# A masked graph attention layer on eight cores: h made beside the loading of x, single mask units, other places for b, D, E and rho

**Profiler page.** How to read it: one execution, slowest core, us unless ns; L and a number is a source line. 1 busy time by engine, 2 the same in 40 slices (tenths; PEclk the granted TensorE clock), 3 DMA queues, 4 the chain that set the end, 5 groups by cost and what they waited for, 6 DMA issues and landing times.

```text
span 232.6 us, 4612 instructions; the slowest of 8 cores (227.8 to 232.6 us)
## 1 busy us (share of the span) xinstructions
PE 198.1 (85%) x1623; PEld 129.7 (56%) x1623; DVE 186.5 (80%) x423; ACT 154.5 (66%) x318; POOL 140.3 (60%) x198
## 2 busy tenths in 40 slices
PE   7687519989996679999999998999999999999900
PEld 6013419856633545655656664655566668888800
DVE  2003969999994869998999989999999579999560
ACT  2021959885557779899999968979999627800020
POOL 1025844999893439879998854859878457900000
PEclk9799956979997557999999999999999999999965
DMA  3999999968759963765573445554700002000100
GB/s 64 313 308 149 161 159 150 142 115 138 128 81 166 160 112 43 135 125 97 100 135 48 85 82 96 90 93 63 117 4 1 0 4 90 0 0 4 67 8 28
DMA packets 6799, 22.47 MB, mean 97 GB/s; under 512 B 1008, under 2 KB 1520, under 8 KB 6768
## 3 DMA queue, kind: packets, MB, share of 16 engines
q0 software_dynamic: 4608, 16.78, 44.4%
q1 hardware_dynamic: 2160, 5.31, 7.3%
HBM read 38.34 MB, written 0.52 MB: 167 GB/s over the span
## 4 chain that ended last, share of the span: by engine, by line
PE 63%; DMA 10%; POOL 8%; DVE 6%; issue 4%; ACT 4%; SPq 2%; DVEq 0%; ACTq 0%
PE acc_ps L1256 46%; DMA mask<-in_adjT 6%; DMA q_sb<-in_xT 5%; PE stat_ps L1201 4%; PE stat_ps L1209 4%; PE acc_ps L1135 4%; ACT branch L631 3%; PE tau_ps L1216 2%; POOL mask L470 2%; DVE q_sb L839 2%; POOL hD L508 2%; POOL q_sb L530 2%; DVE q_sb L850 1%; POOL q_sb L526 1%; SPq L434 1%
## 5 line engine op out<-in xcount | busy, mean ns | idle before, releaser
L1256 PE MATMUL acc_ps<-q_sb,hD 128*128 128x384 f32 (+1 forms) x384 | 123.3, 468 | 2.8 <-DVE q_sb L850 2.1
L631 ACT ACTIVATE branch<-q_sb,b_steep 128x384 bf16<-128x384 f32 (+1 forms) x178 | 94.5, 567 | 20.0 <-DVE q_sb L839 9.9
L839 DVE SCALAR_TENSOR_TENSOR q_sb<-rho_ps,b_col,mask 128x384 f32<-128x384 f32 (+1 forms) x186 | 95.8, 560 | 1.8 <-PE acc_ps L1256 1.3
L517 POOL TENSOR_TENSOR q_sb<-q_sb,above 128x384 f32<-128x384 f32 (+1 forms) x90 | 79.9, 902 | 25.8 <-ACT above L670 24.4
L1256 PEld LDWEIGHTS acc_ps<-q_sb,hD 128*128 128x128 f32 x384 | 70.2, 192 | 36.4 <-POOL q_sb L517 7.8
L670 ACT ACTIVATE above<-tau_row,E_steep 128x384 bf16<-128x384 f32 (+1 forms) x90 | 51.8, 584 | 1.3 <-POOL q_sb L517 0.4
L1201 PEld LDWEIGHTS stat_ps<-mask_parts,mask 128*128 128x128 bf16 x512 | 29.2, 98 | 34.5 <-issue 18.5
L1201 PE MATMUL stat_ps<-mask_parts,mask 128*128 128x7 bf16 (+1 forms) x512 | 32.2, 168 | 14.2 <-DVE branch_parts L789 7.6
L850 DVE SCALAR_TENSOR_TENSOR q_sb<-tau_ps,E_even,q_sb 128x256 f32<-128x256 f32 (+1 forms) x72 | 34.2, 517 | 3.7 <-ACT tau_row L639 3.7
L470 POOL DMA_DIRECT2D mask<-in_adjT x32 | 22.5, 713 | 23.0 <-DMA q_sb<-in_xT 14.8
L1209 PE MATMUL stat_ps<-branch_parts,branch 128*128 128x6 bf16 x470 | 29.1, 166 | 0.0
(11 more groups left out here) (125 smaller groups left out, 112.3 us busy)
## 6 DMA issues: line engine op xcount, KB each, us to landing
mask<-in_adjT POOLq DMA_DIRECT2D x16, 384.0 KB, 7.2
mask<-in_adjT POOLq DMA_DIRECT2D x8, 768.0 KB, 8.2
q_sb<-in_xT SPq DMA_DIRECT2D x8, 512.0 KB, 9.7
mask<-in_adjT POOLq DMA_DIRECT2D x8, 512.0 KB, 6.0
q_sb<-in_x_own SPq DMA_DIRECT2D x1, 512.0 KB, 3.4
out_dram<-q_sb SPq DMA_DIRECT2D x2, 192.0 KB, 2.3
out_dram<-q_sb SPq DMA_DIRECT2D x1, 128.0 KB, 2.5
W_sb<-in_W SPq DMA_DIRECT2D x1, 64.0 KB, 2.0
```

The lines of the kernel that those rows point to most:

```text
L517: nc.gpsimd.tensor_tensor(place, place, above[:, m % NB, 0:WIDTHS[c]], ALU.mult)\
L631: nc.scalar.activation(branch[:, n % NV, 0:WIDTHS[c]], weights_of(c, j)[0], ACT.Sigmoid, bias=b_steep[:, j:j + 1], scale=STEEP).then_inc(b ...
L839: nc.vector.scalar_tensor_tensor(out=place, in0=rho_ps[c % 2][:, 0:WIDTHS[c]], scalar=b_col[:, j:j + 1], in1=mask_of(c, j), op0=ALU.max, o ...
L1256: nc.tensor.matmul(acc_ps[c % 2][:, 0:WIDTHS[c]], hD[:, j, :], weights_of(c, j)[0], start=(j == 0), stop=(j == NT - 1)).then_inc(mm_done, 1)
```

**Starting point.**

| | before |
|---|---|
| time, median of 3 runs | 235.43 us (234.68 to 247.54) |
| the profiled execution | 234.52 us, span 232.6 us |
| first row sum on TensorE | at 33.97 us |
| first product on TensorE | at 84.47 us |
| last product's end | at about 221 us |
| TensorE busy, 0 to 16 us / 16 to 24 us | 11.34 us / 6.42 us |
| 24 to 31.3 us: PE, DVE, POOL busy | 2.35, 5.03, 6.58 us |
| 40 to 60 us: PE, DVE, ACT, POOL busy, granted clock | 18.38, 20.00, 14.13, 19.40 us, 0.91 |
| 60 to 84 us: the same | 18.47, 17.34, 15.79, 13.74 us, 0.77 |
| TensorE busy from 84 to 221 us (137 us) | 134.63 us |
| a h group (8 matmuls), the one at 54.78 us in the chain | 1.00 us |
| VectorE idle for the second unit of the first mask pair | 2.23 us, to 31.29 us |

**Task.**

```python
h = x @ W                                     # x 8192 x 128, W 128 x 128
e = leaky_relu((h @ a_src)[:, None] + (h @ a_dst)[None, :], 0.2)
valid = (adj > 0) & (h.sum(axis=1) != 0)[None, :]
att = where(valid, softmax(where(valid, e, -1e9), axis=1), 0)
L, top = valid.sum(axis=1), att.max(axis=1)
attention = where(att >= 1e-4, att, 0) * L[:, None]
attention = where((top > 1e-4)[:, None], attention, 0)
out = layernorm(x + elu(h + attention @ h))   # over the 128 features
```

**Patch.** Four of the 16 h groups are made by TensorE between the blocks of x's rows, as x lands, and five more after K's transposes; the other seven follow in the loop over chunk 0. They now use two banks, and the rows two others. A mask is made for each unit on its own, not for pairs. POOL makes x_col, D and E; rho's row is ahead of b and D on ScalarE. b_steep is scaled by a number just above 1, so that the branch is 1 or 0, never a half; its columns are then D and -E, without the factor 2 (`branch_parts` has 7 columns with a zero one, the sums lie in `stat[:, :, 0:3]`). Four tiles of chunk 0's weights are POOL's, where there were six. The lead is ten tiles, where it was eight, and the turns and places after it are shifted.

```diff
@@ -52,15 +52,16 @@
     NGX = N // GW
     NM, NV, NB = 8, 8, 4
-    KEPT_TURNS = ((6 * "DPPDPPDPPP")[:58] + 6 * "D", 10 * "DPDPP" + "DPDP" + 6 * "D" + "PDPD",
+    KEPT_TURNS = ((6 * "DPPDPPDPPP")[:58] + "DDDPDP", 11 * "DPDPP" + "DDDDPDPDP",
                   8 * "DPDPD" + 24 * "D")
-    LEAD = 8
+    LEAD = 10
     LEAD_GAIN = (64, 12)
     SUMS_AFTER = 3
     TAU_AFTER = 8
-    TAU_AT = (63, 60)
-    THRESHOLD_AT = (58, 54)
-    ODD_AFTER = (8, 62, 58)
+    TAU_AT = (62, 59)
+    THRESHOLD_AT = (59, 56)
+    SUMS_AT = (58, 55)
+    ODD_AFTER = (8, 61, 58)
     LOAD_AFTER = 7
     OVER_LEAD = 2
     OUT_AT = 3
@@ -69,14 +70,17 @@
     DIRECT = tuple(range(26, 54, 2))
     DIRECT_COPY_AT, DIRECT_TURN_AT = 59, 62
-    POOLED = (15, 23, 31, 39, 47, 55)
+    POOLED = (19, 31, 43, 55)
     POOL_LEAD = 5
     RHO_AT = 10
     SPREAD_AT = 8
+    LEAST_AT, EVEN_AT = 1, 3
     REST_AT = {"negatives": (16, 18), "elu": (44, 48), "moments": (46, 50), "normalised": (56, 60)}
     GATED_AT = ((1, 24), (2, 18))
     MASK_LEAD = 2
+    H_ROWS = (1, 1, 1, 0)
+    H_TURN, H_SPREAD = 1, 5
     PARTS_AT = 6
     GROUP = 4
     HB = 4
...
@@ -84,10 +88,13 @@
     QUADS = 4
     NQ = NH // QUADS
     ROWS = 32 * (QUADS - 1) + 3
-    NHB = 3
+    NHB = 2
+    H_FIRST = sum(H_ROWS) + H_TURN
+    H_HEAD = H_FIRST + H_SPREAD
     ALPHA, THR, EPS = 0.2, 1e-4, 1e-5
     STEEP = float(2 ** 115)
     STEEPER = float(2 ** 126)
+    JUST_ABOVE = 1 + 2.0 ** -23
     TINY = 1e-30
...
@@ -166,7 +171,8 @@
         rho_ps = [bank(f"rho_ps{i}") for i in range(2)]
         tau_ps = [bank("tau_ps"), rho_ps[1]]
         o_ps = bank("o_ps")
-        h_ps = [acc_ps[0], acc_ps[1], o_ps]
+        h_ps = [acc_ps[0], acc_ps[1]]
+        rows_ps = [o_ps, rho_ps[1]]
         s_ps, k_ps = rho_ps, tau_ps[0]
         cols_ps = [stat_ps[1], stat_ps[0], rho_ps[0], rho_ps[1]]
         SK = 8
...
@@ -484,17 +490,26 @@
             for n in range(loaded):
                 load(n)
+            pool.wait_ge(cols_copied, NQ)
+            pool.wait_ge(K_ready, 1)
+            nc.gpsimd.tensor_scalar(x_col[:, 0, :], s_col[:, 0:NR], K_sb[:, 0:1], 0.0, ALU.add, ALU.max)\
+              .then_inc(x_col_link, 1)
+            pool.wait_ge(x_col_link, 1)
+            nc.gpsimd.tensor_scalar(x_col[:, 1, :], x_col[:, 0, :], 80.0, None, ALU.min)\
+              .then_inc(x_col_link, 1)
+            pool.wait_ge(valid_ready, 1)
+            pool.wait_ge(D_ready, 1)
+            nc.gpsimd.tensor_tensor(D_col, D_raw[:, :], valid[:, :], ALU.mult).then_inc(D_valid, 1)
             pool.wait_ge(b_ready, 1)
-            nc.gpsimd.tensor_scalar(b_steep[:, :], b_col[:, :], -STEEP, None, ALU.mult)\
+            nc.gpsimd.tensor_scalar(b_steep[:, :], b_col[:, :], JUST_ABOVE, -STEEP, ALU.mult, ALU.mult)\
               .then_inc(steep_ready, 1)
             pool.wait_ge(D_valid, 1)
-
-            nc.gpsimd.tensor_scalar(minus_D[:, :], D_col, -1.0, None, ALU.mult).then_inc(D_split, 1)
-            three_parts(nc.gpsimd, pool, minus_D[:, :], 1, D_split)
+            nc.gpsimd.tensor_tensor(E_col[:, :], D_col, b_col[:, :], ALU.mult).then_inc(E_ready, 1)
             pool.wait_ge(E_ready, 1)
-            nc.gpsimd.tensor_scalar(twice_E[:, :], E_col[:, :], 2.0, None, ALU.mult).then_inc(E_split, 1)
-            three_parts(nc.gpsimd, pool, twice_E[:, :], 4, E_split)
-            nc.gpsimd.tensor_copy(column(mask_parts, 0), valid[:, :]).then_inc(valid_copied, 1)
+            three_parts(nc.gpsimd, pool, E_col[:, :], mask_parts, 4, 2, E_split)
+            nc.gpsimd.tensor_copy(column(mask_parts, 3), valid[:, :]).then_inc(valid_copied, 1)
+            pool.wait_ge(D_valid, 1)
+            three_parts(nc.gpsimd, pool, D_col, branch_parts, 0, 0, D_split)
             pool.wait_ge(E_even_ready, 1)
             nc.gpsimd.tensor_scalar(E_steep[:, :], E_even[:, :], STEEPER, None, ALU.mult)\
...
@@ -586,22 +601,34 @@
                                h_ps[g % NHB][:, :]).then_inc(h_copied, 1)
+            copied = 0
             for g in range(NQ):
                 act.wait_ge(rows_done, g + 1)
-                nc.scalar.copy(sd_rows[:, g * 512:(g + 1) * 512], h_ps[g % NHB][0:ROWS, :])\
+                nc.scalar.copy(sd_rows[:, g * 512:(g + 1) * 512], rows_ps[g % 2][0:ROWS, :])\
                   .then_inc(rows_copied, 1)
-            act.wait_ge(d_low_ready, 1)
-            nc.scalar.activation(b_col[:, :], d_low[:, :], ACT.Exp, scale=1 - ALPHA).then_inc(b_ready, 1)
-            nc.scalar.activation(D_raw[:, :], d_low[:, :], ACT.Exp, scale=ALPHA).then_inc(D_ready, 1)
-
+                for _ in range(H_ROWS[g]):
+                    h_copy(copied)
+                    copied += 1
+            for _ in range(H_TURN):
+                h_copy(copied)
+                copied += 1
             act.wait_ge(K_ready, 2)
             act.wait_ge(s_spread, 1)
             nc.scalar.activation(rho_row[:, 0:W0], rho_ps[0][:, 0:W0], ACT.Exp, bias=K_sb[:, 1:2],
                                  scale=ALPHA - 1).then_inc(rho_raw, 1)
+            act.wait_ge(d_low_ready, 1)
+            nc.scalar.activation(b_col[:, :], d_low[:, :], ACT.Exp, scale=1 - ALPHA).then_inc(b_ready, 1)
+            nc.scalar.activation(D_raw[:, :], d_low[:, :], ACT.Exp, scale=ALPHA).then_inc(D_ready, 1)
+            h_copy(copied)
+            copied += 1
             act.wait_ge(s_spread, 3)
+            nc.scalar.activation(rho_row[:, W0 + 512:R], stat_ps[0][:, 0:R - W0 - 512], ACT.Relu,
+                                 bias=K_sb[:, 0:1]).then_inc(rho_link, 1)
             nc.scalar.activation(rho_row[:, W0:W0 + 512], rho_ps[1][:, :], ACT.Relu, bias=K_sb[:, 0:1])\
               .then_inc(rho_link, 1)
+            h_copy(copied)
+            copied += 1
             act.wait_ge(rho_link, 2)
             nc.scalar.activation(rho_row[:, W0:R], rho_row[:, W0:R], ACT.Exp,
                                  scale=ALPHA - 1).then_inc(rho_rows_ready, 1)
@@ -672,8 +699,9 @@
                   .then_inc(above_ready, 1)
             for j in range(NT):
-                if j % 3 == 1 and j // 3 < NH:
-                    h_copy(j // 3)
+                if copied < H_HEAD or copied < NH and j >= 4 + 2 * (copied - H_HEAD):
+                    h_copy(copied)
+                    copied += 1
                 if not is_direct(0, j):
                     branches(0, j)
                 if j == DIRECT_COPY_AT:
...
@@ -741,52 +769,35 @@
                 last.then_inc(cols_copied, 1)
             dve.wait_ge(cols_copied, NQ)
             nc.vector.tensor_reduce(d_most[:, :], d_col, AX.X, ALU.max).then_inc(most_ready, 1)
+            nc.vector.tensor_scalar(valid[:, :], sum_col, 0.0, None, ALU.not_equal)\
+              .then_inc(valid_ready, 1)
             dve.wait_ge(most_spread, 1)
             nc.vector.tensor_reduce(K_sb[:, 0:1], k_ps[:, 2 * P:3 * P], AX.X, ALU.max)\
               .then_inc(K_ready, 1)
             dve.wait_ge(K_ready, 1)
+            nc.vector.tensor_scalar(K_sb[:, 1:2], K_sb[:, 0:1], ALPHA - 1, None, ALU.mult)\
+              .then_inc(K_ready, 1)
             nc.vector.tensor_scalar(d_low[:, :], d_col, K_sb[:, 0:1], None, ALU.subtract)\
               .then_inc(d_low_ready, 1)
-            nc.vector.tensor_scalar(K_sb[:, 1:2], K_sb[:, 0:1], ALPHA - 1, None, ALU.mult)\
-              .then_inc(K_ready, 1)
-
-            nc.vector.tensor_scalar(valid[:, :], sum_col, 0.0, None, ALU.not_equal)\
-              .then_inc(valid_ready, 1)
-            dve.wait_ge(d_low_ready, 1)
-            nc.vector.tensor_reduce(d_least[:, :], d_low[:, :], AX.X, ALU.min).then_inc(least_ready, 1)
-            dve.wait_ge(K_ready, 2)
-            nc.vector.tensor_scalar(x_col[:, 0, :], s_col[:, 0:NR], K_sb[:, 0:1], 0.0, ALU.add, ALU.max)\
-              .then_inc(x_col_link, 1)
-            dve.wait_ge(valid_ready, 1)
-            dve.wait_ge(D_ready, 1)
-            nc.vector.tensor_tensor(D_col, D_raw[:, :], valid[:, :], ALU.mult).then_inc(D_valid, 1)
-            dve.wait_ge(x_col_link, 1)
-            nc.vector.tensor_scalar(x_col[:, 1, :], x_col[:, 0, :], 80.0, None, ALU.min)\
-              .then_inc(x_col_link, 1)
-
-            dve.wait_ge(s_spread, 2)
-            nc.vector.tensor_scalar(rho_row[:, W0 + 512:R], stat_ps[0][:, 0:R - W0 - 512], K_sb[:, 0:1], 0.0,
-                                    ALU.add, ALU.max).then_inc(rho_link, 1)
-            dve.wait_ge(D_valid, 1)
-            dve.wait_ge(b_ready, 1)
-            nc.vector.tensor_tensor(E_col[:, :], D_col, b_col[:, :], ALU.mult).then_inc(E_ready, 1)
-
             dve.wait_ge(rho_raw, 1)
             nc.vector.tensor_scalar(rho_ps[0][:, 0:W0], rho_row[:, 0:W0], 1.0, None,
                                     ALU.min).then_inc(rho0_ready, 1)
-
-            dve.wait_ge(E_ready, 1)
-            nc.vector.tensor_scalar(E_even[:, :].bitcast(i32), E_col[:, :].bitcast(i32), -2, None,
-                                    ALU.bitwise_and).then_inc(E_even_ready, 1)
-
-            def twice_parts():
-
```

(116 more changed lines are left out.)

**Outcome.** The kernel now needs 3.9% more time.

The changed kernel takes 244.23 us (median of 4 runs, 243.59 to 245.16). The kernel before took 235.43 us by the median quoted ahead; of its three runs there, 234.68 and 235.43 us are compared. Against these two the ratio is 1.039, with a 95% interval of 1.032 to 1.046: slower by 3.9%. In some runs some of the cores get a lower clock, whatever the kernel, and such runs are left out of all comparisons, medians and counts of runs from here on.

The account below looks back on a forecast made before the run. TensorE was taken to bound the kernel from 84.5 us on, so only the front could shorten: some 4 us from VectorE's sum plus at most 0.5 us from smoother turns, 235.4 - 4.4 = 231.0 us, range 228.0 to 234.6 us.

Parts of the forecast that it names:

- at most 0.5 us more from smoother turns with a lead of ten: Engines' turns under the longer lead: raising it to ten tiles was to gain at most 0.5 us beyond the front's gain.
- From 84.5 us on ... bound by TensorE; the change leaves that work nearly as it is: Stretch of products until 221 us: TensorE, busy 134.6 of 137 us, sets the time and its work stays nearly unchanged.
- The gain of the front: Chunk 0's weights and sums, 24 to 84 us: VectorE's 2.2 plus 3.6 us of waits, less 1.2 and 0.5, some 4 us.
- an unchanged cost per element: VectorE's masks: single ones cost the same per element as pairs and end the 2.2 us wait for a pair's second unit.
- isn't paid out in full: Front: TensorE sheds some 6 us or more of crowded work, only partly gained as VectorE is full from 40 to 60 us.
- The way to the other side: Front: early h groups hold up K, rho's row and b by 2 us, VectorE is overloaded, products start later; 237 us.

**Why the prediction was wrong.**

The prediction said 231.0 us, 4.4 us less than 235.4 us, and the kernel took 8.8 us more. **The main cause is the lead of ten tiles in a ring of weights with no room for it.** With the lead put back to eight and all else of the change kept, the kernel took 233.64 us in place of 244.23 us; with the lead of ten kept and a ring of 78 tiles of 384 for 76, it took 234.05 us; and the kernel before with nothing but a lead of ten took 246.67 us beside 236.2 us. With the lead of ten and the old sharing of the kept tiles between VectorE and POOL it still took 244.13 us, so that sharing is not the cause.

**The step that failed: "at most 0.5 us more from smoother turns with a lead of ten".** The forecast read a lead as slack that can only help and gave it a gain. The measured price is 10.6 us (244.23 - 233.64). The weights that VectorE makes ahead lie in a ring whose tiles come free as TensorE's products are done, so a larger lead takes its room from the other side: the newest tile had to wait for product j - 3 where it had waited for j - 5. TensorE in its turn does not go on to product j before it has summed that tile. The loop product, weights, branch, row sum, product then had two products (1.3 us) to hide behind, where it had four (2.7 us). The other way round, from the weights through ScalarE's branch and its `above` to POOL's kept tile and the product, had four where it had six. VectorE's waits for products rose from 1.3 to 8.0 us on the slowest cores, TensorE's weight loads waited 15.0 us for POOL in place of 7.8 us, and the stretch from first to last product grew from 135.5 to 144.1 us, 8.0 us of it in chunk 0. What the rows before the change showed of it was small, VectorE's 1.3 us of waits for products, and the forecast didn't look at it.

**"From 84.5 us on ... bound by TensorE; the change leaves that work nearly as it is".** The work did stay as it was, but not the bound. That TensorE is busy for 134.6 of 137 us says that nearly every wait is hidden, and not by how much. The margin was the thing that the change spent.

**The gain of the front, "some 4 us".** This term was too large as well. The first product came 1.7 us earlier in the mean of the cores (82.7 to 81.1 us) in one profiled execution of each kernel; with the lead, the ring or the turns altered, and the same work in front, it came at 81.7 to 83.1 us, so the gain is not well known, but it is nowhere near 4 us. With a lead of eight the whole change gave 1.3 us (234.1 beside 235.4 us on one chip). First, the waits of 2.2 us for a mask pair's second load and 3.6 us for a late mask were those of the slowest core; in the mean of the eight cores VectorE waited 1.3 us for pairs and 2.0 us for the first masks of chunk 1. Secondly, the single mask at "an unchanged cost per element" was wrong: in the means of the cores the same units took VectorE 12.8 us before and 14.1 us after. Thirdly, the sum had no term for TensorE, whose gain "isn't paid out in full"; yet VectorE's wait for its last row sums of chunk 0, 1.8 us in the mean of the cores before, was at most 0.2 us in all six profiled executions with the change.

Two kernels with a lead of eight that differ only in single masks or pairs price the masks: single ones save 4.2 us of waits for loads and cost 3.6 us of busy time, and the kernel takes 234.1 us with them (two runs) and 235.3 us with pairs. So they are worth their price. With pairs the kernel's ratio to the kernel before is 0.999 (0.997 to 1.002), but that doesn't show that the rest of the change does nothing: VectorE then waited 5.1 us for mask loads, where before the change it had waited 1.5 us, and what was won elsewhere may have gone into these waits. The kernel before with single masks alone was not run, and what the nine early h groups, the four pooled tiles and the order of rho, b and D each gave was not measured.

**The way to the other side** that the forecast named, h groups holding up K, rho and b until the products start later, at 237 us, did not occur: in the mean of the cores the products started at 81.1 us, where it had been 82.7 us. The kernel was slower for a reason that was not on the list.

**What to carry to other kernels.**

Ahead of raising a lead, write down for the newest tile of the lead which consumer frees its place, and how many steps lie between that consumer and the moment when the tile is needed; here two products of 0.67 us were too few for a loop over three engines, and four left almost no wait. Follow every way back to the consumer, also the one that comes about only because an engine works in order. A producer that waits for its consumer, even for 1.3 us in all, says that a buffer is at times full, and a lead is then raised together with the buffer or not at all. A stretch in which one engine is busy for 98% has no margin in it that the page could show, so ask of each parameter that acts there whether it spends the margin, even if it adds no work.

**What the runs showed of the hardware.**

A mask instruction of VectorE took 0.54 to 0.55 us for 1536 elements and 0.94 to 0.97 us for 3072 where nothing lengthened it, but its mean in chunk 0 was 0.94 us (after the change) and 1.68 us (before). In the places below the extra time is that of the instruction under way on the other engine. Instructions in order of time before the change, core 0 (start us, us), VectorE and then POOL:

```profile
49.85 1.71 DVE L807 TENSOR_SCALAR mask<-mask 128x3072 bf16<-128x3072 bf16 x1
...
55.15 0.97 DVE L807 TENSOR_SCALAR mask<-mask 128x3072 bf16<-128x3072 bf16 x1
```

```profile
49.59 1.05 POOL L508 TENSOR_TENSOR hD<-hD,D_sb 128x512 f32<-128x512 f32 x1
```

POOL's instruction ended at 50.64 us, 0.79 us after the mask had started; 0.79 + 0.95 = 1.74 us, and the mask took 1.71 us. The other way round, after the change and on core 6, POOL's instruction, 0.59 us by the median of its line, took 1.00 us when it started beside a mask of 0.55 us:

```profile
53.01 0.55 DVE L755 TENSOR_SCALAR mask<-mask 128x1536 bf16<-128x1536 bf16 x1
```

```profile
53.00 1.00 POOL L541 TENSOR_SCALAR q_sb<-rho_row,b_col 128x384 f32<-128x384 f32 x1
```

The Trainium skill, page "SBUF — State Buffer", section "Who interferes with whom", says that a VectorE instruction in a mode that uses two ports, which `tensor_scalar` can enter, contends with POOL: whichever of the two issues first holds the shared ports for the whole instruction and the other is blocked. The first place above agrees, where the mask started 0.26 us behind POOL's instruction and took 1.71 us. In the second the starts are 0.01 us apart, so which of the two was first can't be told, and only the longer time shows. By that rule each mask can meet one POOL instruction anew, and cutting seven masks into fourteen doubles the chances of a meeting; the meetings were not counted. The sum fits: 14.7 us for 11.1 us in the kernels that differ in this alone, of which 7 x (2 x 0.55 - 0.96) = 1.0 us would be there without any meeting (an estimate from the times above).
